# Attention over heads moved from VectorE to TensorE as 64x64 products, in a fused attention and expert kernel

## The chip, the cores and the metric

One Trainium2 chip, a program on all 8 of its cores. Each core has 512 of the 4096 tokens and its own copy of all weights; the cores exchange nothing. The metric is the device time in microseconds of the slowest core. In the profile PE is TensorE's matmul, PEld its weight load, DVE VectorE, ACT ScalarE, POOL GpSimd, SP SyncE. Cores 0 to 3 are die 0, cores 4 to 7 die 1.

## The reference

Two pre-norm blocks over tokens x of 256 features. The attention is over the 16 heads of one token, not over the sequence:

```python
n = layernorm(x)
qkv = (n @ W_qkv).reshape(b, s, 3, 16, 16)
q, k, v = qkv[:, :, 0], qkv[:, :, 1], qkv[:, :, 2]
scores = einsum('bshd,bsHd->bshH', q, k) / sqrt(16)
attn = einsum('bshH,bsHd->bshd', softmax(scores), v).reshape(b, s, 256)
x = x + attn @ W_out + b_out

n = layernorm(x)
s = sigmoid(n @ gate_w.T)            # 16 experts in 4 groups
# the 2 groups with the largest maximum, in them the 4 largest experts,
# weights divided by their sum -> combine (token x expert), zero elsewhere
h1, h3 = n @ W1[e].T, n @ W3[e].T    # every expert e, 176 rows each
y = sum_e (silu(h1) * h3 * combine[e]) @ W2[e].T
z = (silu(n @ Ws1.T) * (n @ Ws3.T)) @ Ws2.T    # shared expert, 352 rows
x = x + y + z
```

All experts are computed for all tokens. Everything is float32.

## The kernel before, in words

A core has four tiles t of 128 tokens (a token in each partition). A float32 product is made of three fast ones: each operand is split into a rounded part hi and a rest lo, and `product` adds hi*hi, hi*lo and lo*hi over two halves of the 256 features, six matmuls. The weights lie packed in one array and come in 43 pieces of up to 512 columns through SyncE's queue. For each piece ScalarE makes hi (L293), and the rest lo is made by GpSimd (L535), by VectorE (L677, the set LO_ON_VECTOR, 12 pieces) or by TensorE with the identity (L1209 and L1210, LO_ON_TENSOR, 9 pieces, copied out by ScalarE, L299).

Per tile: statistics and normalisation (VectorE L685 to L709, the inverse root on GpSimd L541), n1_transposed (two TensorE transposes, L1104), hi on ScalarE (n1_hi), lo on VectorE (n1_lo, L715), queries_keys and values (L1093). Then the attention on VectorE and GpSimd: a part n of a tile is 4 heads by 16 heads by 16 elements, 1024 products in a partition (`product`, VectorE L741 or GpSimd L574 by the table ON_POOL) and one reduction of them (`reduced`, L759), 4 parts for the scores and 4 for the values, with maximum, shift, exponential, denominator and division between. Tile 0 has a version of its own (L252, L776, sums on TensorE L1216). Then att_transposed, att_hi, att_lo, projection, residual, the second norm, n2_transposed, n2_hi, n2_lo into xt, router, and routing, 15 small steps on VectorE that leave the weights in comb.

The experts are a sequence of 28 ticks k, seven groups of weight rows (512 five times, 384, 224) for each tile. A tick is up(k,0) and up(k,1) (six matmuls each, into the banks h1 and h3), silu (ScalarE L343), gated (VectorE: one multiplication after `weighted` has put the expert weights on ScalarE, L353 and L880, or one for each expert span, L883), g_transposed (TensorE L1181, into the bank gps), g_split (ScalarE L371), g_rest (VectorE L891, or a copy on ScalarE L362 and GpSimd L595), and down (three matmuls of 256 columns for each block of 128 rows, L1198, into the bank y). finish adds y to the tile, and SyncE stores it.

Each engine has one list of these calls, written out by hand, and works it in order; semaphores join them. On TensorE up(0,0) stands right behind n2_transposed(0) and router(0), and attention of tiles 1 to 3 runs on VectorE and GpSimd between the ticks of the tiles before: att_transposed(1) stands behind down(1), att_transposed(2) behind down(7), att_transposed(3) behind down(13).

Of the kernel before, what the change touches and what calls it, by code (L numbers as in the profile page):

```python
# [26 lines left out]
P = 128  # L27
T, D = 4096 // CORES, 256
TILES = T // P
KD = D // P  # L30
# [3 lines left out]
BANK = 512  # L34

# [57 lines left out]
QUAD = 4  # L93
PARTS = HEADS // QUAD
PROD = QUAD * HEADS * HD
ON_POOL = {1: (1, 3, 5, 6, 7), 2: (0, 1, 3, 4, 5, 6), 3: (1, 3, 5, 7)}

GLO_ON_POOL = {4, 5, 6, 7, 8, 9, 10, 11, 13, 14, 15, 17, 18, 21, 22, 23}

WEIGHTED_ON_SCALAR = {0, 1, 2, 3, 4, 6, 8, 9, 10, 11, 12, 14, 16, 21, 25, 27}  # L100

FIRST_REDUCED = 4


def on_pool(t, n):
    return n in ON_POOL.get(t, ())


def products(t, n, pool):

    done = [(u, m) for u in range(1, t + 1) for m in range(2 * PARTS) if (u, m) <= (t, n)]
    return sum(on_pool(u, m) == pool for u, m in done)


def reductions(t, n):

    return FIRST_REDUCED // 2 * (1 + n // PARTS) if t == 0 else FIRST_REDUCED + 2 * PARTS * (t - 1) + n + 1


def buffer_before(t, n):  # L120

    pool = on_pool(t, n)
    for u in range(1, t + 1):
        for m in range(2 * PARTS):
            if on_pool(u, m) == pool and products(u, m, pool) == products(t, n, pool) - 2:
                return reductions(u, m)
    return 0


def build(nc, x, weights, b_out, out):  # L130
    with ExitStack() as ctx:
# [3 lines left out]
        def ps(name):  # L135
            return ctx.enter_context(nc.psum_tensor(name, [P, BANK], F32))
# [3 lines left out]


# [5 lines left out]
        neg_ident = sb("neg_ident", [P, P], F32R)  # L147

# [3 lines left out]
        xn = [sb(f"xn{i}", [P, D]) for i in range(2)]  # L152
        nt = [sb(f"nt{i}", [P, 2, KD * P], F32R) for i in range(2)]
        xt = [sb(f"xt{i}", [P, 2, KD * P], F32R) for i in range(2)]
        qk = [sb(f"qk{t}", [P, 2 * D]) for t in range(TILES)]
        vt = [sb(f"vt{t}", [P, D]) for t in range(TILES)]
        prod = [sb(f"prod{i}", [P, PROD]) for i in range(2)]
        pool_prod = [sb(f"pool_prod{i}", [P, PROD]) for i in range(2)]
        score, att = sb("score", [P, D]), sb("att", [P, D])
        top, den, rden = sb("top", [P, HEADS]), sb("den", [P, HEADS]), sb("rden", [P, HEADS])  # L160
        stats, mv = sb("stats", [P, 2 * TILES, 6]), sb("mv", [P, 2 * TILES, 2])
        var, rstd = sb("var", [P, 2 * TILES]), sb("rstd", [P, 2 * TILES])
        neg_half = sb("neg_half", [P, 1])
# [3 lines left out]
        comb = [sb(f"comb{i}", [P, E]) for i in range(2)]  # L167
        hold = sb("hold", [P, 1])

        act_g = sb("act_g", [P, 4 * BANK])  # L170
        act_h = [act_g[:, i * BANK:(i + 1) * BANK] for i in range(2)]
        g = [act_g[:, (2 + i) * BANK:(3 + i) * BANK] for i in range(2)]

        wide_prod = act_g[:, :2 * PROD]
        gt = sb("gt", [P, BANK])
# [3 lines left out]
        assert 2 * BANK <= AT_WO  # L179

        h1, h3 = [ps(f"h1_{i}") for i in range(2)], [ps(f"h3_{i}") for i in range(2)]
        gps, y, pa, pb = ps("gps"), ps("y"), ps("pa"), ps("pb")

        consts, bias_in = sem("consts"), sem("bias_in")
        load_in = [sem(f"load_in{i}") for i in range(LOADS)]
        piece_hi, piece_ps = sem("piece_hi"), sem("piece_ps")
        piece_lo_v, piece_lo_p, piece_lo_a = sem("piece_lo_v"), sem("piece_lo_p"), sem("piece_lo_a")
        first_v, first_p, first_sum = sem("first_v"), sem("first_p"), sem("first_sum")
# [6 lines left out]
        prod_v, prod_p, red_done = sem("prod_v"), sem("prod_p"), sem("red_done")  # L195
        top_done, shifted, exp_done = sem("top_done"), sem("shifted"), sem("exp_done")
        den_done, rden_done, att_done = sem("den_done"), sem("rden_done"), sem("att_done")
# [5 lines left out]
        weighted_done, g_done = sem("weighted_done"), sem("g_done")  # L203
        gt_ps, gt_sb, ghi_done = sem("gt_ps"), sem("gt_sb"), sem("ghi_done")
        glo_v, glo_p = sem("glo_v"), sem("glo_p")
# [20 lines left out]
        def wait_split(eng, until):  # L226

            on_vector, on_tensor = (sum(k in of for k in range(until)) for of in (LO_ON_VECTOR, LO_ON_TENSOR))
            at_least(eng, piece_lo_v, on_vector)
            at_least(eng, piece_lo_a, on_tensor)  # L230
            at_least(eng, piece_lo_p, until - on_vector - on_tensor)

        def piece_bank(k):

            return (gps, y)[sum(j in LO_ON_TENSOR for j in range(k)) % 2]

        def first_part(n, eng):

            i = n % PARTS
            terms = slice(i * 4, (i + 1) * 4)  # L240
            if n < PARTS:
                left = qk[0][:, :D].rearrange("p (a s) -> p a s", s=HD)[:, :, None, terms]
                right = qk[0][:, D:].rearrange("p (b s) -> p b s", s=HD)[:, None, :, terms]
            else:
# [42 lines left out]
        def _(act):  # L287
# [76 lines left out]
            def g_split(k):  # L364
# [3 lines left out]
                if k < 2:  # L368
                    act.wait_ge(v_ps, TILES)
# [1048 lines left out]
```

## Time and profile before

| | |
|---|---|
| time, median of 3 runs | 206.28 us |
| lowest and highest run | 205.9 and 206.65 us |
| profiled execution, its slowest core (5), first to last instruction | 210.5 us |
| profiled execution, span of all cores | 199.2 to 210.5 us |
| PE, PEld busy on core 5 | 175.3 us (83%), 149.5 us (71%) |
| DVE busy | 155.8 us (74%) |
| ACT busy | 98.8 us (47%) |
| POOL busy | 110.2 us (52%) |
| DMA | 12.18 MB, nearly all in the first 42 us |

The profile is of one execution and the times are of others. Its page shows core 5, the slowest. The granted clock of TensorE is a share of 2.4 GHz, and differs between the cores. Matmuls overlap, so their pace is read from their starts and not from their durations.

### The profile page before, as it was taken

The numbers are of one execution on the slowest core, as the hardware profiler recorded it, in microseconds if no ns is written. First come the engines' busy times: TensorE is split into PE (matmuls) and PEld (weight loads), VectorE is DVE, ScalarE is ACT, GpSimd is POOL, SyncE is SP. The second block draws the span as 40 slices with busy tenths as digits, with TensorE's granted clock in tenths as the row PEclk, the third lists the DMA queues.
The fourth block names the chain that finished last, engine by engine and source line by source line (L and its number), as shares of the span: only waits on it lengthen the run. The fifth ranks groups of instructions, "written<-read, shape, count | busy, mean of one in ns | idle before, by whom it ended". The sixth has DMA issues, their size and how long they took to land. (4 is left out here: it accounts for less than half of the span.)

```text
span 210.5 us, 2824 instructions; the slowest of 8 cores (199.2 to 210.5 us)
## 1 busy us (share of the span) xinstructions
PE 175.3 (83%) x915; PEld 149.5 (71%) x915; DVE 155.8 (74%) x276; ACT 98.8 (47%) x211; POOL 110.2 (52%) x79
## 2 busy tenths in 40 slices
PE   0384968488916999799789997997999999999995
PEld 0253657333805889798678897885899998889994
DVE  2299999999999899997987979999835335322341
ACT  4259168058725775545255374343352365125430
POOL 3469969966891488964952655394033210012200
PEclk9999999979985988888868888888888888888888
DMA  6999999700000000000000000000000000000000
GB/s 107 228 336 309 288 309 324 277 9 3 0 0 0 0 3 0 0 5 0 2 0 24 1 5 0 0 0 3 0 0 25 5 0 0 0 0 28 0 0 25
DMA packets 4781, 12.18 MB, mean 58 GB/s; under 512 B 640, under 2 KB 1920, under 8 KB 4768
## 3 DMA queue, kind: packets, MB, share of 16 engines
q1 hardware_dynamic: 4720, 11.88, 18.5%
q0 software_dynamic: 48, 0.13, 0.4%
q8 instruction: 7, 0.11, 0.2%
q14 instruction: 6, 0.05, 0.1%
HBM read 11.49 MB, written 0.52 MB: 57 GB/s over the span
## 5 line engine op out<-in xcount | busy, mean ns | idle before, releaser
L1093 PE MATMUL h<-w_hi,xt 128*128 128x512 f32 (+2 forms) x224 | 71.3, 419 | 9.3 <-DVE w_lo L677 5.9
L1093 PEld LDWEIGHTS h<-w_hi,xt 128*128 128x128 f32 x224 | 44.8, 221 | 15.4 <-DVE w_lo L677 6.3
L595 POOL TENSOR_TENSOR w_lo<-gt,w_hi 128x512 fp32r<-128x512 f32 (+2 forms) x16 | 20.0, 1252 | 48.0 <-ACT w_hi L371 48.0
L535 POOL TENSOR_TENSOR w_lo<-loaded,w_hi 128x512 fp32r<-128x512 f32 x22 | 36.0, 1660 | 7.6 <-ACT w_hi L293 7.6
L1093 PE MATMUL h<-w_lo,xt 128*128 128x512 f32 (+2 forms) x112 | 36.0, 407 | 0.0
L1198 PE MATMUL y<-w_hi 128*128 128x256 f32 (+1 forms) x100 | 31.9, 319 | 0.0
L1198 PE MATMUL y<-w_lo,w_hi 128*128 128x256 f32 (+1 forms) x100 | 30.6, 306 | 0.0
L1198 PE MATMUL y<-w_hi,w_lo 128*128 128x256 f32 (+1 forms) x100 | 30.5, 305 | 0.0
L293 ACT ACTIVATE w_hi<-loaded 128x512 fp32r<-128x512 f32 (+3 forms) x43 | 24.6, 616 | 8.8 <-DMA loaded<-weights 8.6
L1093 PEld LDWEIGHTS h<-w_lo,xt 128*128 128x128 f32 x112 | 23.7, 219 | 3.7
L371 ACT ACTIVATE w_hi<-gps 128x512 fp32r<-128x512 f32 (+2 forms) x28 | 15.4, 549 | 17.2 <-PE gps L1181 11.0
L883 DVE SCALAR_TENSOR_TENSOR act_g<-act_g,comb,h 128x176 f32<-128x176 f32 (+10 forms) x38 | 10.8, 340 | 16.4 <-PE gps L1181 12.2
L1198 PEld LDWEIGHTS y<-w_hi 128*128 128x128 f32 (+1 forms) x100 | 22.2, 222 | 0.5
L1198 PEld LDWEIGHTS y<-w_lo,w_hi 128*128 128x128 f32 (+1 forms) x100 | 22.2, 222 | 0.4
L343 ACT ACTIVATE act_g<-h 128x512 f32<-128x512 f32 (+2 forms) x28 | 15.0, 549 | 15.8 <-PE h L1093 11.1
L1198 PEld LDWEIGHTS y<-w_hi,w_lo 128*128 128x128 f32 (+1 forms) x100 | 22.2, 222 | 0.0
L353 ACT ACTIVATE act_g<-act_g,comb 128x176 f32<-128x176 f32 (+10 forms) x50 | 16.1, 398 | 10.6 <-DVE comb L867 10.5
L574 POOL TENSOR_TENSOR pool_prod<-score,vt 128x1024 f32<-128x1024 f32 x8 | 18.9, 2371 | 2.7 <-DVE att L759 1.4
L362 ACT ACTIVATE gt<-gps 128x512 f32<-128x512 f32 (+2 forms) x16 | 9.0, 563 | 23.2 <-PE gps L1181 21.7
L1181 PE MATMUL gps<-ident,act_g 128*128 128x128 f32 (+1 forms) x100 | 18.2, 308 | 0.3 <-DVE w_lo L891 0.3
L677 DVE TENSOR_TENSOR w_lo<-loaded,w_hi 128x512 fp32r<-128x512 f32 (+2 forms) x12 | 14.6, 1217 | 4.1 <-ACT w_hi L293 4.1
L574 POOL TENSOR_TENSOR pool_prod<-qk 128x1024 f32<-128x1024 f32 x7 | 17.1, 2448 | 0.0
(106 smaller groups left out, 288.6 us busy)
## 6 DMA issues: line engine op xcount, KB each, us to landing
loaded<-weights SPq DMA_DIRECT2D x18, 512.0 KB, 16.7
loaded<-weights SPq DMA_DIRECT2D x4, 256.0 KB, 6.7
out<-xs SPq DMA_DIRECT2D x4, 128.0 KB, 1.7
xs<-x SPq DMA_DIRECT2D x1, 384.0 KB, 8.5
loaded<-weights SPq DMA_DIRECT2D x1, 192.0 KB, 17.2
xs<-x SPq DMA_DIRECT2D x1, 128.0 KB, 2.7
bias<-b_out POOLq DMA_DIRECT2D x1, 128.0 KB, 6.7
loaded<-weights SPq DMA_DIRECT2D x1, 128.0 KB, 20.2
```

Source lines behind the costliest of these rows:

```text
L293: copy(w_hi[:, piece_cols(k)], unsplit(k), ACT.Copy).then_inc(piece_hi, 1)
L343: copy(act_h[k % 2][:, :n], h1[k % 2][:, :n], ACT.Silu).then_inc(silu_done, 1)
L353: last = copy(cols, cols, ACT.Copy, scale=comb[t % 2][:, e:e + 1])
L371: copy(g_hi[k % 2][:r, :n], gps[:r, :n], ACT.Copy).then_inc(ghi_done, 1)
L535: tt(w_lo[:, piece_cols(k)], unsplit(k), w_hi[:, piece_cols(k)].bitcast(F32), ALU.subtract).then_inc(piece_lo_p, 1)
L574: tt(pool_prod[index % 2].rearrange("p (g h d) -> p g h d", g=QUAD, h=HEADS), left.rearrange("p (h d) -> p h d", h=QUAD)[:, :, None, :].br ...
L595: tt(g_lo[k % 2][:r, :n], gt[:r, :n], g_hi[k % 2][:r, :n].bitcast(F32), ALU.subtract).then_inc(glo_p, 1)
L677: vec.tensor_tensor(w_lo[:, piece_cols(k)], unsplit(k), w_hi[:, piece_cols(k)].bitcast(F32), ALU.subtract).then_inc(piece_lo_v, 1)
L883: last = vec.scalar_tensor_tensor(g[k % 2][:, c0:c1], act_h[k % 2][:, c0:c1], comb[t % 2][:, e:e + 1], h3[k % 2][:, c0:c1], ALU.mult, ALU. ...
L1093: last = mm(to, left(lp, k), right(rp, k), start=(n == 0 and k == 0), stop=(n == 2 and k == KD - 1))
L1181: last = nc.tensor.transpose(gps[:r, j * P:(j + 1) * P], g[k % 2][:, j * r:(j + 1) * r], ident[:])
L1198: last = mm(y[:, :D], gp[k % 2][:r, rows], wp[:r, w], start=(grp == 0 and j == 0 and m == 0), stop=(grp == GROUPS - 1 and j == c - 1 and m ...
```

## The change

The attention leaves VectorE and GpSimd. For every tile:

- queries_keys_out writes q and k padded to 32 elements a head: 16 of the head, 4 for a mask (written once by `masks`), zeros (written once by GpSimd). qk_transposed turns them by VectorE's transpose in blocks of 32x32, so that the 32 elements of a head lie in partitions and a group of 4 tokens by 16 heads in 64 columns.
- dots(t): 32 float32 products of 32 rows, 64x64 each (q by k of 4 tokens). The mask adds -1e30 where the two tokens differ. They go to two banks of the four that h1 and h3 share; tiles alternate between the two pairs of banks.
- maximum, shift and score_transposed, each over 1024 elements in a partition, softmax_exp over 1024.
- attended(t): 32 float32 products of 64 rows, 32 columns of v in the array and 64 columns moving. One column of v is ones, which gives the denominator.
- divided(t): transpose back from the bank, reciprocal, multiplication.
- v is stored to DRAM (128 KB in rows of 1 KB) and read back by head (two DMAs, 2048 pieces of 64 bytes), both from ScalarE's queue.

Gone are the products, the reductions, tile 0's own version, the weighted passes, the copies gt with their rests on GpSimd, and the splits on TensorE. VectorE has 19 of the 43 pieces, GpSimd 24. gated goes by expert spans always, g_rest is always VectorE's, xt and comb have a buffer for each tile, the second norm has its own xm, and pa and pb are used in halves. All lists are new: the attention of tile 1 to 3 comes as early as it can (attended(3) behind up(2,1)), routing(t) is one block of 15 steps, and the ticks follow one another evenly.

```diff
-LO_ON_VECTOR = {1, 2, 5, 15, 18, 31, 32, 33, 34, 37, 39, 42}
-LO_ON_TENSOR = {3, 4, 10, 12, 20, 22, 23, 27, 28}
+LO_ON_VECTOR = {0, 2, 6, 7, 9, 10, 13, 15, 18, 20, 21, 22, 25, 27, 29, 32, 36, 41, 42}
...
+            def values_back(t):
+                act.wait_ge(v_written[t], 16)
+                at_least(act, o_ps, t - 1)
+                for u in range(2):
+                    act.dma_start(vg[t % 2][64 * u:64 * u + 64, :, :HD], v_by_half[t % 2][u]).then_inc(v_in[t], 16)
...
+            def qk_transposed(t):
+                at_least(dve, score_ps, t)
+                for s in range(2):
+                    vec.transpose(qkt[:, s].rearrange("p t h -> p h t"), qk[:, s]).then_inc(qkt_done, 1)
...
+            def maximum(t):
+                vec.tensor_reduce(top[:], by_pair(dot(t)), AX.X, ALU.max).then_inc(top_done, 1)
+            def shift(t):
+                vec.tensor_tensor(by_pair(score), by_pair(dot(t)), top[:, :, None].broadcast_to([P, EIGHTS, ROWS64]),
+                                  ALU.subtract).then_inc(shifted, 1)
+            def score_transposed(t):
+                vec.transpose(scoret[:], score[:]).then_inc(scoret_done, 1)
+            def divided(t):
+                vec.transpose(ao[:], ops[:].rearrange("p (t h) -> p h t", h=HEADS)).then_inc(ao_done, 1)
+                vec.reciprocal(rden[:, :, None], ao[:, :, HD:HD + 1]).then_inc(rden_done, 1)
+                vec.tensor_tensor(att[:].rearrange("p (h d) -> p h d", d=HD), ao[:, :, :HD],
+                                  rden[:, :, None].broadcast_to([P, HEADS, HD]), ALU.mult).then_inc(att_done, 1)
...
+            def dots(t):
+                pe.wait_ge(qkt_done, 2 * t + 2)
+                at_least(pe, shifted, t - 1)
+                for i in range(8):
+                    for w in range(2):
+                        for u in range(2):
+                            quarter, four = slice(64 * u + 32 * w, 64 * u + 32 * w + 32), slice(4 * i, 4 * i + 4)
+                            at = (8 * w + i) * ROWS64
+                            last = mm(dot(t)[64 * u:64 * u + 64, at:at + ROWS64], qkt[quarter, 0, four, :], qkt[quarter, 1, four, :],
+                                      start=True, stop=True)
+            def attended(t):
+                pe.wait_ge(exp_done, t + 1)
+                pe.wait_ge(v_in[t], 32)
+                at_least(pe, ao_done, t)
+                for i in range(8):
+                    for w in range(2):
+                        for u in range(2):
+                            half, quarter, g = slice(64 * u, 64 * u + 64), 64 * u + 32 * w, 8 * w + i
+                            last = mm(ops[quarter:quarter + 32, i * ROWS64:(i + 1) * ROWS64], vg[t % 2][half, g, :],
+                                      scoret[half, g * ROWS64:(g + 1) * ROWS64], start=True, stop=True)
...
             n1_transposed(0)
             queries_keys(0)
+            values(0)
+            dots(0)
             n1_transposed(1)
             queries_keys(1)
             n1_transposed(2)
+            values(1)
+            attended(0)
+            dots(1)
+            queries_keys(2)
             n1_transposed(3)
             values(2)
+            dots(2)
             queries_keys(3)
+            att_transposed(0)
             values(3)
+            attended(1)
+            dots(3)
             projection(0)
+            attended(2)
             n2_transposed(0)
+            up(0, 0)
             router(0)
             up(0, 1)
+            att_transposed(1)
             up(1, 0)
             up(1, 1)
+            projection(1)
             up(2, 0)
             g_transposed(0)
             up(2, 1)
+            attended(3)
```

VectorE's list from divided(0) to n2_lo(0), which the prediction counts: divided(0), splits 18, 20, 22, maximum(1), split 21, shift(1), qk_transposed(2), n1_lo(3), score_transposed(1), splits 25, 27, 29, maximum(2), split 32, shift(2), qk_transposed(3), att_lo(0), score_transposed(2), divided(1), split 36, maximum(3), residual(0), shift(3), statistics, score_transposed(3), moments, split 41, variance, split 42, normalised(1, 0), n2_lo(0), then routing(0) and att_lo(1). ScalarE's list at the same place: values_out(0), splits 6 to 9, values_back(0), splits 10 to 12, n1_hi(1), splits 13 to 17, queries_keys_out(1), n1_hi(2), softmax_exp(0).

## Rows read from the trace of the kernel before

**Rows 1.** all cores: span, mean granted TensorE clock

```profile
core 2: 203.8 us, clock 0.966
die 0 (median of its cores): 201.2 us, clock 0.966
die 1 (median of its cores): 205.8 us, clock 0.895
```

**Rows 2.** core 2 by stretch: us, busy of PE, PEld, DVE, ACT, POOL, clock, DMA, GB/s

```profile
14.00:55.06 41.06, 29.33 (x124) 19.81 (x124) 40.74 (x42) 23.58 (x49) 35.73 (x21) 1.00 0.65 223
55.06:66.74 11.68, 5.80 (x27) 4.40 (x26) 11.29 (x25) 5.05 (x9) 10.27 (x7) 0.94 0.00 0
66.74:146.16 79.42, 67.86 (x392) 59.10 (x392) 71.80 (x121) 42.50 (x98) 49.33 (x32) 0.92 0.01 3
146.16:201.23 55.07, 55.04 (x369) 50.38 (x369) 26.04 (x79) 23.58 (x49) 10.35 (x10) 1.00 0.02 6
```

**Rows 3.** core 2, timeline of PE: start us, us, line, [idle before <-releaser]

```profile
66.74 1.22 PE L1093 MATMUL h<-w_hi,xt 128*128 128x512 f32 x2 [5.88 <-DVE w_lo L677]
...
107.99 1.22 PE L1093 MATMUL h<-w_hi,xt 128*128 128x512 f32 x2 [3.56 <-DVE act_g L883]
```

**Rows 4.** core 2, chain that ended last: start us, us, what

```profile
146.16 3.04 PE h L1093 x12
...
183.51 1.39 PE h L1093 x6
...
184.91 0.44 PE gps L1181 x4
...
186.73 1.42 PE y L1198 x12
...
201.23 0.42 DVE xs L896
```

**Rows 5.** core 2, timeline of VectorE, routing(3)

```profile
169.75 0.17 DVE L830 TENSOR_SCALAR sig<-sig 128x16 f32<-128x16 f32 x1 [2.11 <-ACT sig L336]
...
174.65 0.17 DVE L867 TENSOR_TENSOR comb<-wsel,wden 128x16 f32<-128x16 f32 x1
```

**Rows 6.** core 2, timeline of PE, front

```profile
32.60 1.99 PE L1216 MATMUL pb<-prod,ident 128*128 128x256 f32 x8 [0.30 <-DVE prod L252]
...
34.24 0.58 PE L1093 MATMUL h<-w_hi,nt 128*128 128x256 f32 x2
...
54.37 0.39 PE L1093 MATMUL pb<-w_hi,xt 128*128 128x16 f32 x2
...
54.61 0.37 PE L1093 MATMUL pb<-w_lo,xt 128*128 128x16 f32 x2
```

**Rows 7.** core 2, VectorE: timeline, groups by form: busy us, mean ns, idle

```profile
66.89 0.69 DVE L677 TENSOR_TENSOR w_lo<-loaded,w_hi 128x512 fp32r<-128x512 f32 x1
...
L677 DVE TENSOR_TENSOR w_lo<-loaded,w_hi 128x512 fp32r<-128x512 f32 x10 | 11.8, 1178 | 3.8 <-ACT w_hi L293 3.8
...
L759 DVE TENSOR_REDUCE att<-pool_prod 128x64 f32<-128x1024 f32 x8 | 9.7, 1209 | 0.0
...
L709 DVE TENSOR_SCALAR xn<-xs,mv,rstd 128x256 f32<-128x256 f32 x8 | 10.1, 1264 | 1.5 <-POOL rstd L541 1.4
```

**Rows 8.** core 2, GpSimd, groups by form

```profile
L535 POOL TENSOR_TENSOR w_lo<-loaded,w_hi 128x512 fp32r<-128x512 f32 x22 | 36.0, 1659 | 7.3 <-ACT w_hi L293 7.3
```

**Rows 9.** core 2, DMA: queue share, issue and us to landing

```profile
q1 hardware_dynamic: 4720, 11.88, 18.1%
...
bias<-b_out POOLq DMA_DIRECT2D x1, 128.0 KB, 7.9
```

**Rows 10.** core 5, chain that ended last

```profile
145.29 3.44 PE h L1093 x12
...
207.92 0.42 DVE xs L896
```

**Rows 11.** core 5, one stretch, columns as in rows 2

```profile
150.00:160.00 10.00, 10.00 (x57) 9.23 (x56) 4.04 (x10) 4.18 (x9) 3.20 (x3) 0.81 0.04 13
```

More of the change, by code:

```diff
@@ L181, in build @@
[L181 to L188, printed above, removed]
+        assert 2 * BANK <= AT_V
@@ L873, in gated @@
                 dve.wait_ge(silu_done, k + 1)
-                at_least(dve, weighted_done, sum(j in WEIGHTED_ON_SCALAR for j in range(k + 1)))
                 dve.wait_ge(h3_ps, k + 1)
                 at_least(dve, gt_ps, k - 1)
-                for e, c0, c1 in [(None, 0, n)] if k in WEIGHTED_ON_SCALAR else spans(grp):
+                for e, c0, c1 in spans(grp):
                     if e is None:
@@ L899, in _ @@
             vec.memset(epick[:, E:], -1.0)
+            masks()
             statistics(0, 0)
@@ L934, in _ @@
-            first_product(7)
-            first_reduced(1)
-            inverse_denominator(0)
-            first_joined(1)
-            divide(0)
-            product(1, 0)
+            split_piece(13, 15)
+            divided(0)
+            split_piece(18, 20, 22)
+            maximum(1)
+            split_piece(21)
+            shift(1)
+            qk_transposed(2)
+            n1_lo(3)
+            score_transposed(1)
+            split_piece(25, 27, 29)
+            maximum(2)
+            split_piece(32)
@@ L940, in _ @@
+            shift(2)
+            qk_transposed(3)
             att_lo(0)
-            product(1, 2)
+            score_transposed(2)
+            divided(1)
+            split_piece(36)
+            maximum(3)
             residual(0)
-            reduced(1, 0)
+            shift(3)
             statistics(1, 0)
+            score_transposed(3)
             moments(1, 0)
+            split_piece(41)
             variance(1, 0)
-            reduced(1, 1)
+            split_piece(42)
             normalised(1, 0)
-            reduced(1, 2)
@@ L950, in _ @@
             n2_lo(0)
-            reduced(1, 3)
-            routing(0, 0)
-            maximum(1)
-            routing(0, 1, 2)
-            shift(1)
-            routing(0, 3, 4, 5, 6, 7, 8)
-            split_piece(15)
-            routing(0, 9, 10, 11, 12)
-            split_piece(18)
-            routing(0, 13, 14)
-            split_piece(31)
+            routing(0, *range(15))
+            att_lo(1)
             gated(0)
-            product(1, 4)
-            denominator(1)
             gated(1)
-            reduced(1, 4)
@@ L1293, in _ @@
             up(10, 1)
+            down(5)
             up(11, 0)
+            projection(2)
+            up(11, 1)
+            down(6)
             g_transposed(8)
-            up(11, 1)
             up(12, 0)
+            down(7)
+            up(12, 1)
             g_transposed(9)
-            down(7)
-            att_transposed(2)
+            up(13, 0)
+            n2_transposed(2)
+            up(13, 1)
+            g_transposed(10)
             down(8)
-            projection(2)
-            g_transposed(10)
@@ L1332, in _ @@
             up(19, 1)
             g_transposed(16)
-            projection(3)
-            down(14)
+            up(20, 0)
+            n2_transposed(3)
+            up(20, 1)
+            g_transposed(17)
             down(15)
-            up(20, 0)
-            g_transposed(17)
-            up(20, 1)
-            n2_transposed(3)
+            up(21, 0)
+            router(3)
+            up(21, 1)
+            g_transposed(18)
+            up(22, 0)
             down(16)
-            g_transposed(18)
```

839 lines of the change are left out of this document (275 added, 564 removed).

## The prediction, made before the changed kernel ran

> **What bounds the kernel now.** I first looked at the span and the granted clock of every core [rows 1], because the page shows the slowest core, and that one is not typical. The four cores of die 0 ran at a granted clock of 0.966, those of die 1 at 0.895 in the median, and core 5, the one on the page, at less. Core 2 is the slowest of die 0 with a span of 203.8 us. The timed runs have a median of 206.28 us, 2.5 us more than that span, whereas the page's span of 210.5 us lies above all of them. So I make the sum on core 2: a span of 203.8 us, plus 2.5 us for what lies around it.
>
> The busy time by stretch [rows 2] shows two regimes. From 14 to 55 us VectorE is busy 40.7 of 41.1 us, TensorE 29.3: the front is bound by VectorE, which does the normalisations, tile 0's attention and weight splits. At 55.06 us TensorE starts the expert products, and then stands 5.9 us for a split weight. From 66.7 to 146.2 us VectorE is still busy 71.8 of 79.4 us (attention of tiles 1 to 3 between the gated products), and TensorE waits for it: 5.88 us at 66.74 and 3.56 us at 107.99 are the longest of its idle stretches [rows 3]. After each it goes on at the lower clock level (1.2 GHz): the pairs of 512 columns at first come at twice their later spacing. From 146.2 us to the end TensorE is never idle (55.04 of 55.07 us, granted clock 1.00, the level of 2.4 GHz) and VectorE has half its time free. So attention on VectorE costs what the middle stretch loses, and nothing after 146 us can get shorter but by TensorE work.
>
> **The expert stream after the change.** Its price comes from the chain in the last stretch [rows 4]: 1.39 us for six products of 512 columns, 0.44 for four turned blocks, 1.42 for twelve products of 256. A tile has ten sets of 512, two of 384 (1.04 each in proportion) and two of 224 (0.67): 17.3 us. Its 25 blocks going down cost 25/4 x 1.42 = 8.9 us, the turning 25/4 x 0.44 = 2.75, projection, router and the small turnings about 1.8. That is 30.7 us a tile, 123 us for four, of which about 1 us of tile 0 lies ahead of the stream: 122 us. One batch of attention, attended(3), now stands inside the stream, 3.8 us (below). The gated products keep their spans and go all to VectorE, g_rest too: some 7 + 4.2 us a tile, with residual, statistics, routing and the rest about 19 us against TensorE's 31, and nothing of GpSimd's runs beside them. So TensorE binds.
>
> What stalls remain I looked for where the routing is now one block. Between its first and last step lie 5.1 us [rows 5], with some 1.5 us of other work and waiting in them, so 3.6 alone. After router(1) TensorE has up(7,0), g_transposed(4), up(7,1), down(2) and up(8,0), 6 us, before it needs g_rest(4), which VectorE gives at about 0.4 + 3.6 + 0.6 + 0.7 = 5.3 us: covered. After router(2) and router(3) it needs the gated product behind the routing after 4.6 us, and that comes at 4.6: even. Only at the start is something late: att_lo(1) is queued behind routing(0) on VectorE, projection(1) waits for it some 1.1 us. I add 2 us for latencies. The stream is then 122 + 3.8 + 3 = 129 us, against 201.23 - 55.06 = 146.2 us now. Gain 17 us. If TensorE stands over 3 us before the stream, it starts at the lower level, up to 3 us; I take 1.5.
>
> **The price of a small product** is in no row. dots(t) and attended(t) are 32 products each of 64 columns in float32, eight batches in all. Below: four float32 products of 256 columns start at 32.60 and what follows them at 34.24, 0.41 us each [rows 6]; in proportion 0.10 us for 64 columns, 3.3 us a batch. Above: pairs of records with only 16 columns still come every 0.24 us [rows 6], 0.12 a record; a float32 product is two records (the four products before 34.24 are eight records in [rows 6]), so 64 x 0.12 = 7.5 us. The new stationary operands have 64 or 32 columns, not 128, so I stay nearer the first: 3.8 us. If tiles of the array overlap, a batch could fall to some 2 us.
>
> The Trainium skill (TensorE: Matmul & The Clock Gate, Part 3: Packing small matmuls — row/col tiling) says that products in different row groups of the array run concurrently; neighbouring products here alternate among them. By it a batch would be at the lower end or under. No row of before shows such a pair, so the sum does not use it.
>
> **The front after the change.** The first product of the stream, up(0,0), needs n2_lo(0), which VectorE reaches only after the scores of all four tiles and all 19 of its weight pieces. Its list up to there, by starts rather than durations (records overlap by 0.08 us):
> - 19 splits. Alone one takes 0.69 us, its mean is 1.18 [rows 7]: it is slowed while GpSimd works, which splits 24 pieces now, at 1.66 us each [rows 8]. I take 1.0 each, 19 us (11.4 to 22.4).
> - 12 passes over 1024 elements (maximum, shift, transpose of the scores): a reduction of that size takes 1.21 us [rows 7], 1.13 by starts: 13.6 us. Slowed as the splits are (1.18 for 0.69) it would be 23 us, the upper end.
> - 8 transposes of 512: no row shows one; by elements 0.6 us, 4.8 us. The contended 1.18 gives an upper end of 9.4.
> - divided(0) and (1): 0.65 + 0.24 + 0.7 each, 3.2 us.
> - five normalisations, 1.26 us in the mean beside GpSimd [rows 7], 0.8 taken, with 0.75 of statistics each, and 0.34 each for six lo halves and the residual: 10.5 us with what is small. The masks and memsets lie in the wait for the first tile, which nobody needs otherwise.
> Sum 51 us. The banks of scores that up(0..1) waits for are free with shift(3), ahead of n2_lo(0), and cost nothing. By 14 us about 5 are done, as now, and if it never waited VectorE would be through at 60 us. But it waits: dots(0) can begin at about 16.5 us (the fourth piece lands at 14 us), VectorE's work in between takes it to 24, then maximum, shift, transpose and ScalarE's exponential, behind queries_keys_out(1), give exp(0) at 31; attended(0) ends at 35 to 37 us, and divided(0), behind which 30 us of VectorE's list stand, waits 5 to 6 us for it. The last turn (n2_transposed, hi, lo) adds 1.4. That is 67.5 us, 12.4 later than now. The 24 pieces of GpSimd, 30 to 40 us from about 10, and ScalarE's 43 pieces (23.6 of 41 us busy now [rows 2], with four exponentials of 1.0 more) end before that.
>
> **Sum.** 203.8 + 12.4 - 17.2 + 1.5 = 200.5 us of span, 203.0 us of time, 1.6% faster. POOL's products, the sixteen copies to gt and the 50 weighted passes that go away cost nothing now where TensorE binds; in the middle their gain is in the 17 us.
>
> **The rivals.**
> 1. The small products are dear (7.5 us a batch). Batch 0's dots hide behind VectorE's splits until 24 us; attended(0) adds 3.7, dots(1) about 2, dots(3) 3.7, attended(3) 3.7: some 13 us, 216 us or a little under, slower. It decides from 4.8 us a batch on, where 3.5 us are lost. For it: the floor in the 16-column rows. Against: half the columns to load.
> 2. The values come late. They now go to DRAM and back in 2048 pieces of 64 bytes a tile. v is written from 17 us on, while the weight queue is full (to 42 us). The bias, as large, took 7.9 us to land then [rows 9]; ScalarE waits for the write before values_back(0), with piece 10 and n1_hi(1) queued behind it. By bytes the way back is under 1 us; by pieces, at the mean 125 ns of a packet now (18.1% of 16 engines x 203.8 us over 4720), 128 pieces an engine are 16 us. I take 6, which gives v_in(0) at about 31, just in time; at 16 attended(0) moves to 41, and dots(1) and divided(0), queued behind, with it: 203 + 10 = 213 us. It decides from 3.5 us of delay on.
> 3. The clock. Die 1 had its stream at 0.81 of 2.4 GHz [rows 11]: on core 5 the same last stretch lasted from 145.29 to 207.92 [rows 10] against 146.16 to 201.23 [rows 4], 62.6 for 55.1 us, 1.137 times. With a stream of 129 us bound by TensorE throughout, cores that are granted 0.81 take 17.5 us longer, 220 us. Against: the timed runs of now, close together, don't look it, and die 0 held 1.00 in a wholly dense stretch of all its cores [rows 1, 2]. The same page of the Trainium skill (Part 1: The HAM clock gate) has a peak-current limit of 13/16 for a die with at least three cores in dense matmuls; by that rule the denser stream is hit more. Here die 1's clock agrees (0.81), die 0's does not.
> 4. The front runs without waits: small products overlap, GpSimd seldom slows VectorE, the values are in time. Stream at 60 us and 2 us less for attended(3): 203.0 - 9.5 = 193.5 us.
>
> **How the numbers follow.** Forecast (197 to 207 us by its own terms) 0.45; rival 1 0.17; rival 2 0.13; rival 3 0.10; rival 4 0.15. A measurement of this kernel tells about 0.3% from no change. Within the forecast's case I give 0.35 faster, 0.05 same, 0.05 slower; rival 4 is faster, and of rival 2 a mild form of 0.03: 0.53 faster, 0.05 same, 0.42 slower. The range leaves rival 3 and the edges out: 193 to 216 us.
>
> **What would show it.** Right: TensorE's first xt product at 65 to 70 us, a stream of 126 to 132 us with hardly an idle stretch, VectorE at 60% in it, the 32 small products of a batch in 3.5 to 4.5 us. Wrong: a batch at 7 us; attended(0) released by the v DMA; a granted clock of 0.81 on both dies; stalls in front of g_transposed or up released by VectorE.

## The result, and the profile after

The changed kernel takes 214.89 us (median of 5 runs, 214.23 to 215.71) against 205.9 us for the kernel before on the same chip (204.95 to 206.65). The ratio is 1.0453, with a 95% interval of 1.0394 to 1.0512: 4.5% slower. The forecast was 203.0 us, faster, so its sign is wrong; 214.9 lies inside its range of 193 to 216. Timed again later, the pair gave 215.24 us and a ratio of 1.0448 (1.0397 to 1.0498). Medians below are of all runs, while ranges and ratios leave out those in which one die took over 1% longer at a lower clock, or that lie over 1.5% above the fastest of their kernel; of the 15 runs of the kernel before that stand beside three of the experiments 13 were such (the two others took 206.54 and 208.17 us), so these three have a time here and no ratio.

First the cores, as in [rows 1]: span and mean granted clock.

```profile
core 2: 210.6 us, clock 0.959
...
die 0 (median of its cores): 210.9 us, clock 0.910
die 1 (median of its cores): 210.8 us, clock 0.899
```

Core 2 is typical now by its span and stands beside core 2 of before; its mean clock is above that of the other seven (0.886 to 0.935). By stretch it answers to [rows 2], in the same columns; the stretches are the front, its last part, and the expert stream in two halves.

```profile
14.00:55.00 41.00, 14.95 (x227) 12.25 (x226) 22.35 (x34) 18.37 (x37) 20.03 (x20) 1.00 0.75 223
55.00:76.80 21.80, 11.24 (x278) 9.31 (x278) 20.07 (x29) 11.53 (x21) 12.71 (x11) 0.78 0.15 20
76.80:146.00 69.20, 67.84 (x449) 58.97 (x450) 35.02 (x141) 24.45 (x40) 1.10 (x2) 0.95 0.01 3
146.00:208.00 62.00, 60.83 (x407) 54.84 (x405) 28.58 (x93) 19.36 (x36) 0.55 (x1) 1.00 0.02 5
```

The stream is what the change promised: TensorE is busy 98% of it and VectorE half. The front is not. From 14 to 55 us no engine works more than 22.4 of 41 us, VectorE included, which had 40.7 of 41.1 before [rows 2]. The clock of 1.00 in this row does not fit the pace in it: the six products of 512 columns from 27.67 us take 2.9 us, as long as the six at 76.84, where the clock is 0.50; cores 1, 3, 5 and 6 show 0.63 to 0.66 here. The timeline of TensorE (start, duration, what, and in brackets the idle time before and what ended it) shows where it stands:

```profile
16.33 1.99 PE L849 MATMUL scores<-work 32*64 32x64 f32 x64 [1.37 <-DVE work L529]
...
27.67 1.22 PE L803 MATMUL qps<-w_hi,nt 128*128 128x512 f32 x2 [7.57 <-DVE nt L511]
...
45.77 1.93 PE L864 MATMUL ops<-work,vg 64*32 64x64 f32 x64 [13.47 <-issue]
47.63 1.98 PE L849 MATMUL scores<-work 32*64 32x64 f32 x64
...
62.01 1.10 PE L864 MATMUL ops<-work,vg 64*32 64x64 f32 x64
...
76.84 1.22 PE L803 MATMUL scores<-w_hi,xt 128*128 128x512 f32 x2 [0.93 <-DVE xt L519]
```

attended(0), line 864, waits 13.47 us, and "issue" says that no engine released it. dots(1) is queued behind it. The first xt product starts at 76.84 us where it was forecast at 67.5. ScalarE's queue tells what attended(0) waits for (ACTq rows are its DMA issues):

```profile
15.41 0.34 ACTq L266 DMA_DIRECT2D v_dram<-vt  x1
15.80 2.19 ACT L240 ACTIVATE w_hi<-loaded 128x512 fp32r<-128x512 f32 x4 [0.42 <-ACT vt L261]
22.77 1.66 ACTq L273 DMA_DIRECT2D vg<-v_dram  x2
24.47 1.67 ACT L240 ACTIVATE w_hi<-loaded 128x512 fp32r<-128x512 f32 x3 [6.48 <-issue]
...
32.75 6.82 ACTq L266 DMA_DIRECT2D v_dram<-vt  x1
39.62 2.19 ACT L240 ACTIVATE w_hi<-loaded 128x512 fp32r<-128x512 f32 x4 [6.89 <-issue]
46.06 2.23 ACTq L273 DMA_DIRECT2D vg<-v_dram  x2
48.33 2.19 ACT L240 ACTIVATE w_hi<-loaded 128x512 fp32r<-128x512 f32 x4 [6.53 <-issue]
```

The write of tile 0's values is issued at 15.41 and has landed at 22.77; ScalarE stands for it, and with it splits and n1_hi(1). The read is issued at 22.77, and its data come with attended(0) at 45.77. Twice more ScalarE stands over 6.5 us. VectorE shows what that does to it, and the tile's own rows how long the reads take:

```profile
25.14 0.69 DVE L469 TENSOR_TENSOR w_lo<-loaded,w_hi 128x512 fp32r<-128x512 f32 x1 [5.18 <-ACT w_hi L240]
...
47.76 0.72 DVE L553 STREAM_TRANSPOSE ao<-ops 128x512 f32<-128x512 f32 x1 [12.52 <-PE ops L864]
```

```profile
DMA to landing us min/median/max: 2.5/3.5/22.2
```

VectorE, which sets the start of the stream, idles 5.18 + 12.52 us. Of the eight halves of reads one takes 22.2 us, the median 3.5: later tiles' reads run when the weights are in. On the other seven cores the longest took 19.7 to 24.1 us. The queues, beside the 18.1% of [rows 9]:

```profile
DMA packets 13680, 13.28 MB, mean 63 GB/s; under 512 B 9024, under 2 KB 10816, under 8 KB 13664
...
q1 hardware_dynamic: 4720, 11.88, 18.3%
q10 hardware_dynamic: 8896, 1.05, 3.3%
```

8896 packets carry the 1.05 MB of values out and back, where 4720 carry the 11.88 MB of weights, x and results.

### The profile page after: what moved, and what is told of

The parts are those of the page before. It is cut to its first block, busy times and chain, and to the rows that moved or that the text cites. A ratio compares the mean times of both kernels' runs of the same rounds, so it can differ in the third digit from the quotient of the medians.

```text
span 212.0 us, 3537 instructions; the slowest of 8 cores (207.7 to 212.0 us)
## 1 busy us (share of the span) xinstructions
PE 157.4 (74%) x1368; PEld 137.3 (65%) x1368; DVE 111.3 (52%) x312; ACT 77.9 (37%) x137; POOL 40.0 (19%) x49
## 3 DMA queue, kind: packets, MB, share of 16 engines
q1 hardware_dynamic: 4720, 11.88, 17.8%
q10 hardware_dynamic: 8896, 1.05, 3.3%
HBM read 12.01 MB, written 1.05 MB: 62 GB/s over the span
## 4 chain that ended last, share of the span: by engine, by line
PE 57%; DVE 14%; DMA 14%; issue 6%; ACT 4%; ACTq 2%; POOL 2%; DVEq 0%; POOLq 0%
PE scores L803 31%; PE ops L934 15%; DMA v_dram<-vt 10%; PE qps L916 5%; DMA bias<-b_out 3%; PE qps L803 3%; DVE w_lo L469 3%; DVE top L537 2%; ACTq L273 2%; PE pb L803 2%; DVE work L630 2%; DVE work L548 2%; ACT L291 1%; DVE work L529 1%; ACT w_hi L240 1%
## 5 line engine op out<-in xcount | busy, mean ns | idle before, releaser
L803 PE MATMUL scores<-w_hi,xt 128*128 128x512 f32 (+2 forms) x224 | 69.2, 391 | 3.2 <-DVE work L630 2.3
L803 PEld LDWEIGHTS scores<-w_hi,xt 128*128 128x128 f32 x224 | 38.7, 195 | 8.4 <-DVE work L630 3.2
L630 DVE SCALAR_TENSOR_TENSOR work<-work,comb,scores 128x176 f32<-128x176 f32 (+6 forms) x88 | 25.2, 343 | 25.5 <-PE qps L916 14.2
L419 POOL TENSOR_TENSOR w_lo<-loaded,w_hi 128x512 fp32r<-128x512 f32 (+2 forms) x24 | 29.4, 1249 | 25.1 <-ACT w_hi L240 25.1
L803 PE MATMUL scores<-w_lo,xt 128*128 128x512 f32 (+2 forms) x112 | 33.0, 376 | 0.0
L934 PE MATMUL ops<-w_hi 128*128 128x256 f32 (+1 forms) x100 | 28.8, 288 | 0.0
L934 PE MATMUL ops<-w_lo,w_hi 128*128 128x256 f32 (+1 forms) x100 | 28.1, 281 | 0.0
L934 PE MATMUL ops<-w_hi,w_lo 128*128 128x256 f32 (+1 forms) x100 | 28.0, 280 | 0.0
L803 PEld LDWEIGHTS scores<-w_lo,xt 128*128 128x128 f32 x112 | 21.0, 194 | 3.7
L934 PEld LDWEIGHTS ops<-w_hi 128*128 128x128 f32 (+1 forms) x100 | 18.8, 188 | 0.6
```

Source lines behind the costliest of these rows:

```text
L419: tt(w_lo[:, piece_cols(k)], unsplit(k), w_hi[:, piece_cols(k)].bitcast(F32), ALU.subtract).then_inc(piece_lo_p, 1)
L630: last = vec.scalar_tensor_tensor(g[k % 2][:, c0:c1], act_h[k % 2][:, c0:c1], comb[t][:, e:e + 1], h3[k % 2][:, c0:c1], ALU.mult, ALU.mult)
L803: last = mm(to, left(lp, k), right(rp, k), start=(n == 0 and k == 0), stop=(n == 2 and k == KD - 1))
L934: last = mm(y[:, :D], gp[k % 2][:r, rows], wp[:r, w], start=(grp == 0 and j == 0 and m == 0), stop=(grp == GROUPS - 1 and j == c - 1 and m ...
```

## The experiments

All were set beside the kernel before on their chip. Spans and starts of the experiments are those of core 3; in the changed kernel core 3 has attended(0) at 47.29 and the first xt product at 78.33.

**No trip at all.** The values are neither written nor read; attended(t) works with a constant in place of v.

```diff
-                act.dma_start(v_dram[t % 2], vt[t % 2][:]).then_inc(v_written[t], 16)
-            values_back(0)
...
-                pe.wait_ge(v_in[t], 32)
```

> Leaves out the way of the values through DRAM, the write and the read, for all four tiles; attended uses a constant in the place of v and waits for no DMA. Theory A (the late values of tile 0 hold the front): on core 2 of the changed kernel attended(0) started at 45.8 us and stood 13.5 us; without the trip it starts at about 32.5, the first xt product comes at 60 to 64 us instead of 76.8, and the time is 198 to 203 us, some 13 us less. Rival B (VectorE's list and the weights hold the front anyway, the wait was hidden): the first xt product stays above 72 us and the time above 210. Rival C (the small products are dear): the batches take their 1.9 us here too and little changes, over 210.

Measured: 199.95 us (199.32 to 201.38), ratio 0.9701 (0.9647 to 0.9755). In TensorE's timeline nothing is late any more, and VectorE is busy 46.29 of the 49.5 us from 14 us to the first xt product (the row has the columns of [rows 2]):

```profile
28.34 1.58 PE L844 MATMUL ops<-work,vg 64*32 64x64 f32 x64 [0.20 <-ACT work L262]
...
63.50 1.22 PE L784 MATMUL scores<-w_hi,xt 128*128 128x512 f32 x2 [0.93 <-DVE xt L500]
```

```profile
14.00:63.50 49.50, 24.79 (x507) 20.20 (x505) 46.29 (x62) 30.00 (x56) 35.60 (x30) 0.72 0.56 177
```

The way of the values costs 15 us, more than the 9 us that were lost. Without it the change would give 3%.

**Only tile 0's read left out.** The write stays, ScalarE doesn't stand for it at that place, and attended(0) has a constant.

```diff
-            values_back(0)
-                pe.wait_ge(v_in[t], 32)
+                if t:
+                    pe.wait_ge(v_in[t], 32)
```

> Leaves out only the read of tile 0's values from DRAM (a constant stands in for them in attended(0)); the writes of all tiles and the reads of tiles 1 to 3 stay. Theory A1 (tile 0's read alone is the harm, 22 us to landing against 3.5 for the others): 199 to 204 us, like the kernel without any trip. Rival A2 (the trips of the later tiles hold ScalarE and cost as much: its two waits of 6.5 to 6.9 us lie at 33 to 48 us): 206 to 211 us, between the two.

Measured: 202.18 us (201.3 to 202.42), ratio 0.9792 (0.9746 to 0.9838); attended(0) at 29.31, first xt product at 65.70. Some 13 of the 15 us hang on tile 0, though the other three trips still take place (ScalarE stands 6.52 us for one of them).

**The read in rows.** The same 128 KB come back as 128 rows of 1 KB into an unused tile, where the change reads 2048 pieces of 64 bytes; attended(t) waits for them as before, and works with a constant.

```diff
-                    act.dma_start(vg[t % 2][64 * u:64 * u + 64, :, :HD], v_by_half[t % 2][u]).then_inc(v_in[t], 16)
+                    act.dma_start(vb[t % 2][64 * u:64 * u + 64, :], v_dram[t % 2][64 * u:64 * u + 64, :]).then_inc(v_in[t], 16)
```

> The read back brings the same bytes in rows of 1 KB, 128 pieces a tile instead of 2048, into a tile that nobody reads; attended uses a constant in the place of v but waits for the DMA as before. Theory E (it is the number of pieces that waits behind the weight packets): the read of tile 0 lands in 5 to 8 us as the bias and the write do (7 us), attended(0) starts at 32 to 34 us, time 199 to 204 us. Rival F (any DMA on the second queue is late while the weights come, whatever its pieces): it still takes 15 us or more, time 210 us or above.

Measured: 206.93 us (205.83 to 207.46), ratio 1.0021 (0.9972 to 1.0071). From ScalarE's queue, TensorE's and VectorE's:

```profile
15.55 0.34 ACTq L267 DMA_DIRECT2D v_dram<-vt  x1
...
22.76 1.12 ACTq L274 DMA_DIRECT2D vb<-v_dram  x2
23.93 1.67 ACT L241 ACTIVATE w_hi<-loaded 128x512 fp32r<-128x512 f32 x3 [5.79 <-issue]
```

```profile
32.20 1.10 PE L865 MATMUL ops<-work,vg 64*32 64x64 f32 x64 [1.09 <-ACT work L278]
33.23 1.14 PE L850 MATMUL scores<-work 32*64 32x64 f32 x58
39.35 0.48 PE L850 MATMUL scores<-work 32*64 32x64 f32 x6 [4.99 <-issue]
```

```profile
24.59 0.69 DVE L470 TENSOR_TENSOR w_lo<-loaded,w_hi 128x512 fp32r<-128x512 f32 x1 [4.50 <-ACT w_hi L241]
...
42.15 0.69 DVE L470 TENSOR_TENSOR w_lo<-loaded,w_hi 128x512 fp32r<-128x512 f32 x1 [3.78 <-ACT w_hi L241]
```

attended(0) is released by the exponential now, not by the read, which took at most 32.20 - 22.76 = 9.4 us under the same load (the slower of its two halves landed after 8.8). So the number of pieces makes the read long, 8 us of time. The forecast of 199 to 204 failed: ScalarE still stands 5.79 us for the write, which was in rows all along, and 6.70 us at tile 1's; VectorE waits 4.50 and 3.78 us for it. Something stops TensorE inside dots(1) too (last section), but VectorE never waits for TensorE there, so this trace shows no time lost by it.

From the same two kernels comes an estimate of what a piece costs. On core 3 the read took 23.8 us in pieces and 8.8 in rows; spread over 16 engines that is 128 and 8 pieces each, so 15.0 / 120 = 0.125 us for every piece more. By the queues' shares a packet of ScalarE's queue takes 3.3% x 16 x 212.0 us / 8896 = 13 ns by itself, and one of the load queue 18.0% x 16 x 212.0 us / 4720 = 129 ns. A small piece would then cost about what one packet of the loads takes, as if it waited for one each time. The 7 to 9 us that rows need beside the loads are not explained by this.

**The read asked for later.** The same, with one line of ScalarE's list moved.

```diff
-            values_back(0)
             split_piece(10, 11, 12)
             n1_hi(1)
+            values_back(0)
```

> The kernel that reads the values back as 128 rows of 1 KB and works with constant values (206.9 us), with the place of tile 0's read on ScalarE moved behind the splits of pieces 10 to 12 and n1_hi(1). If ScalarE's standing for the write (5.8 us there) is what lies between 206.9 and the 202.2 of the kernel without tile 0's read, these steps now run while the write is under way: attended(0) starts at 29 to 30 us, the first xt product of the stream at 65 to 67 us, 201.5 to 204.5 us. If that standing costs nothing and the rest is traffic: 206 to 208 us.

Measured: 204.76 us (204.09 to 205.64). The first xt product is at 65.88, as in the kernel without tile 0's read, but the time is just above what I expected, and attended(0) waits 5.20 us, until 31.98, now for the read in rows, 9 us after its issue at 22.84. What is hidden on ScalarE comes back in part at TensorE.

What these kernels have in common is read from VectorE's waits ahead of the stream (core 3, from 14 us to the first xt product, all in us):

| kernel | waits for ScalarE's hi parts | waits for attended(0) | first xt product | time |
|---|---|---|---|---|
| no trip | 0 | 0 | 63.50 | 199.95 |
| tile 0's read left out | 3.6 | 0 | 65.70 | 202.18 |
| rows, asked for later | 1.8 | 3.4 | 65.88 | 204.76 |
| rows | 8.3 | 0 | 69.63 | 206.93 |
| changed | 5.4 | 14.1 | 78.33 | 214.89 |

Start and time rise in the same order. Between the kernels without tile 0's read and with rows, 4.8 us apart in time and 3.9 in their start, the waits differ by 4.7 us, all of it VectorE waiting behind ScalarE.

**The loads held back.** SyncE issues the loads from piece 11 on only when tile 0's values are back.

```diff
+                if k == HELD_FROM:
+                    sp.wait_ge(v_in[0], 32)
```

> All of the computation is there. SyncE's queue holds the weight loads from the ninth on (piece 11 and later) until the values of tile 0 are back. Theory A (the read is slow because its 2048 pieces share the 16 engines with the full weight queue): it lands in 3 to 5 us instead of 22, attended(0) starts at 33 to 37 us, the weights end 4 to 6 us later, which is not needed as ScalarE splits the last of them at 70 us; time 201 to 207 us. Rival D (the read is slow by itself, its pieces are small): it still takes 10 us or more, and with the weights late too the time is 213 us or above.

Measured: 209.3 us (208.75 to 209.52), ratio 1.0136 (1.0083 to 1.0188), above the expected 201 to 207. The queue of ScalarE:

```profile
16.43 0.35 ACTq L269 DMA_DIRECT2D v_dram<-vt  x1
...
18.20 0.66 ACTq L276 DMA_DIRECT2D vg<-v_dram  x1
...
44.36 1.49 ACTq L276 DMA_DIRECT2D vg<-v_dram  x2
45.90 3.23 ACT L243 ACTIVATE w_hi<-loaded 128x512 fp32r<-128x512 f32 x6 [7.94 <-issue]
```

With no loads beside it the write lands in 1.8 us where it took 7.4, the halves of the read in 2.6 and 3.1 us where they took 19.4 and 22.2, and attended(0) doesn't wait for the read (35.11, released by the exponential). So the load queue is the other half of the cause: pieces and company together make the 22 us. As a remedy it is poor. Tile 1's trip meets the held loads and costs ScalarE 7.94 us, and ScalarE waits 6.98 us for the late weights.

**One part of the array at a time.** The loops of dots and attended turned round.

```diff
-                for i in range(8):
-                    for w in range(2):
-                        for u in range(2):
+                for w in range(2):
+                    for u in range(2):
+                        for i in range(8):
```

> The changed kernel with the loops over the small products turned round: the eight products of one part of the array follow one another, where they alternated among four parts. Same products, same results, same trip of the values. A batch of 32 took 1.10 to 1.16 us at the full clock in the changed kernel, against 3.8 in the prediction. Theory P (products in different parts of the array overlap, and only that makes a batch cheap): a batch now takes 3.3 us or more, the total of eight batches grows by 12 us or more, of which those of the front partly lie beside other work: 218 to 226 us. Rival Q (a product of 64 columns with a small stationary operand is cheap by itself): batches of 1.1 to 2 us and 213 to 216 us.

Measured: 231.7 us (231.6 to 232.19), above the expected 218 to 226: most batches of the front fall at the lower clock level, where one takes 5.8 to 6.0 us. Batches from TensorE's timeline, the first at the lower clock level, the other two late in the front near the full one:

```profile
52.19 5.98 PE L849 MATMUL scores<-work 32*64 32x64 f32 x64
...
74.16 3.23 PE L864 MATMUL ops<-work,vg 64*32 64x64 f32 x64
77.32 3.40 PE L849 MATMUL scores<-work 32*64 32x64 f32 x64
```

3.23 us for 32 products is what the prediction's lower bound gave (3.3, from 0.10 us for 64 columns). Alternating among four parts of the array, the same 32 take 1.10 to 1.16 us, a third. Theory P holds; whether it is the products that overlap or the loading of their stationary operands, these rows don't tell apart. The Trainium skill (TensorE: Matmul & The Clock Gate, Part 3: Packing small matmuls — row/col tiling) says that products on different tiles of the array run at the same time; these two orders agree with it, 3.23 against 1.10 us.

**The values turned on the chip, first form.** No DRAM: ScalarE copies v into heads of 32 columns, VectorE transposes blocks, TensorE places them by 32 products with the identity, ScalarE copies them to vg.

```diff
+                vec.transpose(vpt[:].rearrange("p t h -> p h t"), vp[:]).then_inc(vpt_done, 1)
...
+                            last = mm(qps[64 * u:64 * u + 64, g * PAD:(g + 1) * PAD], vpt[q:q + 32, 4 * i:4 * i + 4, :],
+                                      ident[q:q + 32, q:q + 32], start=True, stop=True)
```

> The changed kernel's attention with the whole of its result, but the values reach the layout of attended(t) without DRAM: copied by ScalarE into heads of 32 columns (a column of ones among them), turned by VectorE's block transpose (128 x 512, about 0.97 us a tile, four tiles), placed by 32 small float32 products with the identity into the bank of queries and keys (in two halves, one after the other, some 1.5 to 2.5 us a tile), and copied to SBUF by ScalarE (about 0.6 us a tile), after n1_hi(1). Theory A (the trip to DRAM is what makes the changed kernel slow): the kernel without any trip took 199.95 us; VectorE's three transposes ahead of the stream add 3 us, the added products and the wait of queries_keys(1) for the bank 0 to 2 us: 202 to 206 us, taken 203.5, faster than the kernel before by 0.3 to 2%. If it stays at 212 to 216 us, theory A falls, or what replaces the trip is as dear as the trip.

Measured: 215.56 us (214.67 to 216.79), a miss. attended(0) is on time at 29.24, but the rest of the front isn't:

```profile
50.94 3.91 PE L859 MATMUL qps<-ident,vpt 32*64 32x32 f32 x64 [4.07 <-DVE vpt L522]
55.64 1.19 PE L800 MATMUL qps<-w_hi,nt 128*128 128x512 f32 x2 [0.79 <-ACT vg L262]
```

TensorE waits for the turned block, spends 3.91 us (at the lower clock level) on products that alternate between two parts only, and queries_keys waits for the bank. VectorE waits 7.6 us for hi parts and 6.0 for queries and keys ahead of the stream, which begins at 76.30. In this form the replacement is as dear as the trip.

**The same on four parts.** Two banks as targets, so that all four parts take turns and queries_keys has its bank to itself; the steps stand later in the lists.

```diff
-                            last = mm(qps[64 * u:64 * u + 64, g * PAD:(g + 1) * PAD], ...
+                            last = mm((ops, pa)[w][64 * u:64 * u + 64, i * PAD:(i + 1) * PAD], ...
```

> The kernel that turns the values on the chip, with the two faults of its first form taken away: the 32 identity products of a tile alternate among all four parts of the array (two banks as targets, none of them that of queries and keys), where in the first form only two parts alternated and a batch took 3.3 to 3.9 us; and queries_keys(t+1) no longer waits for the copy out of the bank. Placed where VectorE and TensorE have the data. If theory A and theory P hold: a batch of identity products takes 1.1 to 2 us, VectorE's list grows by three transposes of 512 elements, 3 us ahead of the stream, against the kernel with no trip (first xt product at 63.5 us, 199.95 us): first xt product at 66 to 69 us, 202 to 206 us, taken 204. If instead what replaces the trip is as dear wherever it stands: 210 us or more.

Measured: 206.53 us (205.58 to 207.06), ratio 1.001 (0.9979 to 1.0041), a little over the expected 202 to 206 and level with the kernel before. A batch takes 1.1 us (38.81 to 39.94); the first xt product starts at 67.36, inside the expected 66 to 69. So the first form was dear by its order on two parts, its bank or its places in the lists; as all three changed together, their shares stay open.

**VectorE's last five splits moved behind n2_lo(0).** Five pieces of weights that the stream needs late leave the list in front of it.

```diff
-            split_piece(36)
...
-            split_piece(41)
-            split_piece(42)
...
             n2_lo(0)
+            split_piece(29, 32, 36, 41, 42)
```

> The kernel of four parts, with VectorE's last five weight splits (pieces 29, 32, 36, 41, 42; 0.65 us each alone) moved behind n2_lo(0), into the 5.1 us in which VectorE stood in the kernel with no trip, waiting for the router. If VectorE's list sets the start of the stream, the first xt product comes 3 to 4 us sooner than in the kernel of four parts, and the time falls by 2.5 to 4 us, to 198.5 to 202 us, unless the up products of later groups then wait for these pieces. If something else sets the start: no gain.

Measured: 202.35 us (201.4 to 203.16), ratio 0.9806 (0.9756 to 0.9855): 2% faster than the kernel before and 6% than the changed one. VectorE's timeline:

```profile
64.08 0.42 DVE L510 TENSOR_TENSOR xt<-pa,xt 128x256 fp32r<-128x256 f32 x1 [1.19 <-ACT xt L276]
64.42 2.96 DVE L460 TENSOR_TENSOR w_lo<-loaded,w_hi 128x512 fp32r<-128x512 f32 x5
67.30 1.04 DVE L525 STREAM_TRANSPOSE vpt<-vp 128x512 f32<-128x512 f32 x1
69.65 0.17 DVE L575 TENSOR_SCALAR sig<-sig 128x16 f32<-128x16 f32 x1 [1.31 <-ACT sig L282]
```

The five splits take 2.96 us of a wait for the router that was 4.17 us in the kernel of four parts; the first xt product comes 2.8 us sooner (64.56), and the time falls by 4.2 us. I had expected 3 to 4 us of the start, 2.5 to 4 of the time and at most 202 us, so all three lie just outside; on the eight cores the start comes 1.0 to 6.4 us sooner. VectorE's list sets the start of the stream.

## Why the prediction was wrong

**The step that failed** is the price of the way through DRAM: "By bytes the way back is under 1 us; by pieces, at the mean 125 ns of a packet now [...] 128 pieces an engine are 16 us. I take 6, which gives v_in(0) at about 31, just in time". The read took 22.2 us, and attended(0) waited for it, one of the signs of being wrong that the prediction names. The nearer estimate was the one by pieces, and even that was short; that it came near is partly luck, as its 125 ns are the mean of large weight packets, while a small one takes 13 ns by itself. The choice of 6 rested on no row. Between bounds of 1 and 16 I had taken the value that happened to cost nothing. The row nearest in kind, with packets counted and the queue full, pointed to the 16. Rival 2 named the mechanism, its queue (dots(1) and divided(0) behind attended(0)) and 213 us, and got 0.13. With 22 us in place of its 16 it is what happened: attended(0) at 45.8.

Two things were missing from rival 2's own sum. ScalarE's standing for the write was named, but not priced: 6.48 us at the first, with n1_hi(1) late, so that TensorE waited 7.57 us for queries_keys(1); then 6.89 and 6.53 us. And beside the loads rows already need 7 to 9 us, to which the pieces come on top. The runs part pieces and loads: rows in place of pieces, 9 us; no loads, 3 us. The Trainium skill (DMA: Bandwidth & Descriptors, Queues, rings and completion order) says that each DMA engine takes turns between the queues, a packet from one and then from the next; that agrees with reads of 2.5 to 3.5 us alone and 22.2 beside the loads, though no row shows the turns themselves.

By differences of the medians: about 8 us for the pieces (214.9 to 206.9), 5 for the rest of tile 0's trip (to 202.2), 2 for the other three (to 200.0). By the ratios to the kernel before, which leave out what the chips differ by, it is 9, 5 and 2.

**Point by point:**
- The stream was to take 129 us, and up to 3 more for the clock, of which I took 1.5. From 76.84 to the last VectorE result at 208.03 it is 131.2 us; without the trip 129.9 (63.50 to 193.44). Right. Its price list holds: six products of 512 columns 1.39 to 1.40 us, twelve of 256 1.42, as in [rows 4]. TensorE idles before hardly any of them, and the routing block is short: from 173.66 to 176.62, 3.0 us where [rows 5] had 4.9 and I reckoned 3.6.
- The clock: after standing 5.02 us before n2_transposed(0), TensorE has a granted clock of 0.50 from 76.8 to 84.0 us, so 1.2 GHz, and the first two sets of six take 2.93 and 2.76 us. That costs 3 us, twice what I took.

```profile
76.80:84.00 7.20, 7.16 (x21) 5.90 (x22) 1.64 (x14) 2.89 (x4) 0.00 (x0) 0.50 0.00 0
```

- The small product: 3.8 us a batch forecast, 1.10 to 1.16 measured at the full clock and 1.9 to 2.0 at the lower one. The term was two to three and a half times too large. attended(3) costs the stream 1.1. The lower bound was right for one part of the array; the overlap, left out of the sum since no row showed it, is real. Rival 1 has no footing.
- VectorE's list: 51 us forecast, to put the first xt product at 67.5. Without the trip it starts at 63.50 (59.1 to 63.7 over the cores), 4 us sooner. The work was priced right in sum: from 14 us on 46 us were left, and 46.3 were measured. What fell away is the wait of 5 to 6 us for attended(0), which starts at 28.34 where I had 31 and takes 1.6 us where I had 3.8. Single prices in the changed kernel: score transpose 1.22, maximum 1.21, shift 1.21, as reckoned; the transposes of 512 elements 1.04 where I took 0.6; splits 0.86 in the mean where I took 1.0 (1.10 in the front of the kernel with no trip).

```profile
L469 DVE TENSOR_TENSOR w_lo<-loaded,w_hi 128x512 fp32r<-128x512 f32 x18 | 15.0, 857 | 8.1 <-ACT w_hi L240 8.1
...
L529 DVE STREAM_TRANSPOSE work<-work 128x512 f32<-128x512 f32 x8 | 7.7, 1040 | 2.8 <-ACT work L254 2.8
L548 DVE STREAM_TRANSPOSE work<-work 128x1024 f32<-128x1024 f32 x4 | 4.9, 1220 | 0.0
```

- Rival 3 (a granted clock of 0.81) did not happen: core 5 of die 1 has 1.00 from 100 us to the end, in a denser stream than the one in which it had 0.81 [rows 11]. Nor was 0.81 the clock of die 1 before, as the prediction has it: from 150 to 160 us cores 4 and 5 had 0.81, cores 6 and 7 had 1.00. So that trace doesn't bear out for die 1 as a whole the limit that the prediction cites, and now no core shows it. Why is open.
- Rival 4 (193.5 us) asked for cheap batches and values in time. Without the trip both hold, and it is 199.95: the front is mostly VectorE's own work, 46.3 of 49.5 us, and hardly waits for products.

VectorE is busy 48% of the stream, where 60% was forecast.

So of the sum 203.8 + 12.4 - 17.2 + 1.5, the 17.2 stood and the 12.4 became 21.8 (76.84 - 55.06), by the trip. The forecast of 203.0 lies 3 us above the kernel with no trip.

## What to carry to other kernels

When a change moves data by a new road, price the road by the row nearest to it in kind (so many pieces, with this queue beside them), not by a value between the bounds; if the sum only comes out well because a transfer is "just in time", the rival that says otherwise deserves the larger chance. Count separately the engine that must stand for the first half of a round trip, and everything that its list holds behind that wait. Small products are cheap when neighbours lie on different parts of TensorE's array and three times as dear when they don't, so a change of layout can be done by products with the identity; and work that an engine does ahead of the stream belongs behind it wherever the stream needs it late.

## What the runs showed that I had not expected

- A small write waits too: 128 KB in rows, the write of tile 0's values took 7.4 us beside the loads and 1.8 without them. In the changed kernel the issue itself of the second write holds ScalarE for 6.82 us, against 0.34 for the first, and the write lands only 13.3 us after its issue, at 46.05, just behind the read that was asked for ahead of it on the same queue (attended(0) starts at 45.77).
- In the kernel with the read in rows dots(1) stops after 58 of its 64 records, for 4.99 us on core 3 and 3.37 to 4.86 on the others, and at the same record in the kernel that asks later (2.02 to 3.75 us). No semaphore stands there. With no trip the same place shows 0.3 to 0.8 us on five of eight cores, with only tile 0's read left out 0.2 to 1.4 us on seven. A fixed place in the program that grows with the DMA traffic looks like the instructions themselves arriving late; that wasn't tested. In the changed kernel TensorE stood long before that place for the values, and the stop isn't seen.
- 32 float32 products of 64 columns in 1.10 us are 34 ns each, 17 ns a record, against 0.41 us for a product of 256 columns over the whole array [rows 6].
